# An eight-core audio tower: token choice and table clearing handed from VectorE to GpSimd, under new issue orders on every engine

## What was changed

- GpSimd instead of VectorE clears zk and zq at the start and sets the ones in zk.
- For pairs 0 to 2 the choice of tokens moves: ScalarE copies the spread weights out of PSUM, GpSimd makes the comparisons in 12 steps, PE sums them by matmuls with a column of ones, ScalarE copies the ranks, GpSimd forms the mask, multiplies and adds. Pair 3's choice stays on VectorE. The output store of pairs 0 to 2 waits for GpSimd.
- The bundled steps of PE (attention scores and values, experts up and down, second attention's values) become steps of their own, and the constant matmuls can go to any bank.
- All four orders and FILLS are replaced; the diff shows their ends.

```diff
-PE_ATTEND = [x for n in range(18) for x in ([f"sc{n}"] if n < 16 else []) + ([f"pv{n - 2}"] if n >= 2 else [])]
+PE_ATTEND, PE_WEIGHED = [f"sc{n}" for n in range(16)], [f"pv{n}" for n in range(16)]
...
-PE_EXPERTS = [x for e in range(E + 2) for x in ([f"z{e}"] if e < E else []) + ([f"o{e - 3}", f"o{e - 2}"] if e > 2 and e % 2 else [])]
+PE_UPS, PE_DOWNS = [f"z{e}" for e in range(E)], [f"o{e}" for e in range(E)]
...
-PE_VALUES = [x for k in range(CHUNKS + 1) for x in ([f"pv{k - 1}"] if k else []) + ([f"pt0_{k}", f"pt1_{k}"] if k < CHUNKS else [])]
+PE_TURNED, PE_VALUES = [f"pt{m}_{k}" for k in range(CHUNKS) for m in range(2)], [f"pv{k}" for k in range(CHUNKS)]
...
+POOL_CHOOSE = [f"{what}{n}" for n in range(4) for what in ("less", "same")] + ["before", "kept", "taken", "fed", "out"]
...
 PE_ORDER = """
...
-route:2 ffz0:2 idle:3.27 ffz1:2 idle:3.13 ffo:2 spread:1 ffT:2 idle:3.7 val:3.0 idle:3.8 val:3.1 idle:3.7 val:3.2
-idle:3.16 val:3.3 idle:3.7 val:3.4 idle:3.8 val:3.5 idle:3.7 val:3.6 idle:3.8 val:3.7 idle:3.7 val:3.8 idle:3.8
-val:3.9 idle:3.9 val:3.10 spread:2 val:3.11 idle:3.38 val:3.12 idle:3.8 val:3.13 idle:3.7 val:3.14 idle:3.8 val:3.15
-idle:3.7 val:3.16 idle:3.7 y1T:3 idle:3.3 yn1T:3 idle:3.6 proj1:3 idle:3.36 h3T:3 idle:3.7 route:3 ffz0:3 ffz1:3
-spread:3 ffo:3 ffT:3
...
+idle:3.3 val:2.14 idle:3.7 val:2.15 idle:3.13 vw:2.7 idle:3.10 y1T:2 idle:3.12 spread:1 idle:3.4 yn1T:2 idle:3.114
+proj1:2 idle:3.57 h3T:2 idle:3.7 route:2 idle:3.3 ffz0:2 idle:3.10 spread:2 idle:3.10 ffz1:2 idle:3.1 cn:0 idle:3.6
+ffo:2 idle:3.6 ffT:2 idle:3.6 val:3.0 idle:3.19 val:3.1 idle:3.25 vw:3.0 val:3.2 idle:3.7 val:3.3 idle:3.7 vw:3.1
+idle:3.34 val:3.4 idle:3.7 val:3.5 idle:3.7 vw:3.2 val:3.6 idle:3.7 val:3.7 idle:3.10 cn:1 idle:3.8 vw:3.3 val:3.8
+idle:3.7 val:3.9 idle:3.7 vw:3.4 idle:3.18 val:3.10 idle:3.14 val:3.11 idle:3.7 vw:3.5 idle:3.3 val:3.12 idle:3.7
+val:3.13 idle:3.7 vw:3.6 idle:3.49 val:3.14 idle:3.7 val:3.15 idle:3.7 vw:3.7 idle:3.8 y1T:3 idle:3.1 cn:2 idle:3.1
+yn1T:3 idle:3.6 proj1:3 idle:3.32 h3T:3 idle:3.7 route:3 ffz0:3 idle:3.4 ffz1:3 idle:3.9 spread:3 idle:1.2 ffo:3
+idle:1.7 ffT:3
...
 DVE_ORDER = """
-nt:0 sc:0 ng:0 fk:0 frow:0.1 frow:0.3 frow:0.5 nt:1 lc:0.0 frow:0.7 lc:0.1 yn:0 sc:1 h1:0 ng:1 lg:0 G:0 yn:1 h1:1 nt:2
-lg:1 G:1 mx:0 nh:0 fq:0 mx:1 max:0.0 sc:2 nh:1 max:0.1 max:0.2 fq:1 max:0.3 max:0.4 ng:2 yn:2 max:0.5 max:0.6 h1:2
-lg:2 G:2 nt:3 max:0.7 sc:3 mx:2 ng:3 nh:2 yn:3 max:1.0 max:1.1 h1:3 lg:3 max:1.2 max:1.3 G:3 max:1.4 max:1.5 max:1.6
-ba:0 max:1.7 bn:0 mx:3 nh:3 max:2.0 yn:4 h1:4 max:2.1 lg:4 G:4 max:2.2 max:2.3 ba:1 max:2.4 bn:1 max:2.5 max:2.6
-max:2.7 mx:4 nh:4 max:3.0 max:3.1 max:3.2 max:3.3 max:3.4 max:3.5 ba:2 bn:2 max:3.6 max:3.7 lk:0 ch:0.0 ch:0.1 ch:0.2
-ch:0.3 ch:0.4 ch:0.5 ch:0.6 ch:0.7 ch:0.8 ch:0.9 ch:0.10 ch:0.11 ch:1.0 ch:1.1 ba:3 ch:1.2 ch:1.3 ch:1.4 ch:1.5 ch:1.6
-ch:1.7 ch:1.8 ch:1.9 bn:3 ch:1.10 ch:1.11 ch:2.0 ch:2.1 ch:2.2 ch:2.3 ch:2.4 ch:2.5 ch:2.6 ch:2.7 ch:2.8 ch:2.9
-ch:2.10 ch:2.11 ch:3.0 ch:3.1 ch:3.2 ch:3.3 ch:3.4 ch:3.5 ch:3.6 ch:3.7 ch:3.8 ch:3.9 ch:3.10 ch:3.11 rest:0
+nt:0 sc:0 ng:0 fk:0 frow:0.1 frow:0.3 lc:0.0 nt:1 frow:0.5 frow:0.7 lc:0.1 yn:0 sc:1 h1:0 ng:1 lg:0 G:0 yn:1 h1:1 nt:2
+lg:1 G:1 mx:0 nh:0 fq:0 mx:1 max:0.0 max:0.1 nh:1 sc:2 fq:1 max:0.2 max:0.3 yn:2 ng:2 h1:2 max:0.4 max:0.5 max:0.6
+max:0.7 lg:2 G:2 nt:3 sc:3 mx:2 ng:3 nh:2 yn:3 max:1.0 max:1.1 max:1.2 h1:3 lg:3 max:1.3 G:3 max:1.4 max:1.5 max:1.6
+ba:0 bn:0 mx:3 nh:3 max:1.7 max:2.0 max:2.1 yn:4 max:2.2 h1:4 max:2.3 lg:4 G:4 max:2.4 max:2.5 ba:1 max:2.6 max:2.7
+bn:1 mx:4 nh:4 max:3.0 max:3.1 max:3.2 max:3.3 max:3.4 ba:2 max:3.5 max:3.6 bn:2 max:3.7 lk:0 ba:3 bn:3 ch:3.0 ch:3.1
+ch:3.2 ch:3.3 ch:3.4 ch:3.5 ch:3.6 ch:3.7 ch:3.8 ch:3.9 ch:3.10 ch:3.11 rest:0
...
 POOL_ORDER = """
...
-kept:2.2 hf:4 kept:2.3 gains:3 rests:3.0 rests:3.1 kept:2.4 kept:2.5 order:0 kept:2.6 kept:2.7 kept:3.0 h3:2 kept:3.1
-keep:3 hr:2 kept:3.2 residual:2 kept:3.3 kept:3.4 kept:3.5 kept:3.6
...
+kept:2.2 gains:3 rests:3.0 rests:3.1 residual:1 kept:2.3 kept:2.4 kept:2.5 kept:2.6 kept:2.7 kept:3.0 po:0.0 po:0.1
+hr:2 kept:3.1 po:0.2 po:0.3 po:0.4 po:0.5 po:0.6 po:0.7 h3:2 po:0.8 po:0.9 po:0.10 po:0.11 po:1.0 po:1.1 po:1.2
+kept:3.2 keep:3 po:1.3 po:1.4 kept:3.3 po:1.5 po:1.6 po:1.7 kept:3.4 po:1.8 po:1.9 kept:3.5 po:1.10 po:1.11 po:2.0
+residual:2 po:2.1 kept:3.6 po:2.2 po:2.3 po:2.4 po:2.5 po:2.6 po:2.7 po:2.8 po:2.9 po:2.10 po:2.11
...
-POOL_CONSTANTS = 4
+POOL_CONSTANTS = 12
 POOL_CLEARED = 9
 MIDDLE_KNOWN = 12
-FIRST_CONSTANTS = 27
-DVE_CONSTANTS = 41
-PROJECTIONS_KNOWN = 36
+FIRST_CONSTANTS = 24
+DVE_CONSTANTS = 38
+PROJECTIONS_KNOWN = 33
...
+        later = zq[:].rearrange("p h r -> p (h r)").bitcast(F32)[:, 3 * T:3 * T + TP]
         all_ones = zq[:].rearrange("p h r -> p (h r)").bitcast(F32)[:, 2 * T:3 * T]
         taken = sb("taken", [TP, PAIRS, 4])
+        late_zk = zk[:].rearrange("p h r -> p (h r)").bitcast(F32)[0:TP]
+        late_zq = zq[:].rearrange("p h r -> p (h r)").bitcast(F32)[0:TP]
+        routed = late_zk[:, 0:(PAIRS - 1) * (2 * T + 4)].rearrange("p (i c) -> p i c", i=PAIRS - 1)
+        compared = late_zk[:, (PAIRS - 1) * (2 * T + 4):(PAIRS - 1) * (2 * T + 4) + 2 * T].bitcast(BF16).rearrange("p (n j) -> p n j", n=4)
+        equals = late_zk[:, (PAIRS - 1) * (2 * T + 4) + 2 * T:(PAIRS - 1) * (2 * T + 4) + 3 * T].bitcast(BF16).rearrange("p (n j) -> p n j", n=4)
+        ranked = sb("ranked", [TP, PAIRS - 1, 4])
+        one_b = ones[:].bitcast(BF16)[0:TP, 1:2]
...
-                sp.wait_ge(*dve_c.of("ch11", i))
+                sp.wait_ge(*(dve_c.of("ch11", 0) if i == PAIRS - 1 else pool_c.of("out", i)))
...
-                def step(n):
-
-                    if n < 16:
-                        scores(n)
-                    if n >= 2:
-                        values(n - 2)
-
-                return step
+                return scores, values
...
-                def step(e):
-
-                    if e < E:
-                        up(e)
-                    if e > 2 and e % 2:
-                        for late in (e - 3, e - 2):
-                            pe.wait_ge(*pool_f.of(f"hp{late}", n))
-                        down(e - 3)
-                        down(e - 2)
-
-                return step
+                def downs(e):
+
+                    for late in (e, e + 1):
+                        pe.wait_ge(*pool_f.of(f"hp{late}", n))
+                    down(e)
+                    down(e + 1)
+
+                return up, downs
...
+            def ranks(i):
+
+                pe.wait_ge(*pool_c.of("before", i))
+                for n in range(4):
+                    t, u = n // 2, n % 2
+                    parts = [compared[:, m + u, TP * t:TP * t + TP] for m in (0, 2)] + [equals[:, n]]
+                    for m, part_ in enumerate(parts):
+                        last = pe.matmul(bank(i)[0:TP, RANKS_AT + n:RANKS_AT + n + 1], part_, one_b, start=m == 0, stop=m == 2)
+                last.then_inc(*pe_ranked.step("ranks"))
...
+            def any_bank(b):
+
+                return bank(b) if b < 4 else (ps_v, ps_x, ps_y, ps_u)[b - 4]
+
             def stand_in(b, many):
 
 
                 for _ in range(many):
-                    pe.matmul(bank(b)[:, 0:STAND_IN], still[:, 0:P], still[:], start=True, stop=True)
-
-            def stand_by(_, many):
+                    pe.matmul(any_bank(b)[:, 0:STAND_IN], still[:, 0:P], still[:], start=True, stop=True)
+
+            def stand_by(b, many):
 
 
                 for _ in range(many):
-                    pe.matmul(ps_y[:, 3 * P:4 * P], still[:, 0:P], still[:, 0:P], start=False, stop=False, skip_group_check=True)
+                    pe.matmul(any_bank(b)[:, 3 * P:4 * P], still[:, 0:P], still[:, 0:P], start=False, stop=False, skip_group_check=True)
...
+            def ranks(i):
+
+                act.wait_ge(*pe_ranked.of("ranks", i))
+                act.copy(ranked[:, i], bank(i)[0:TP, RANKS_AT:RANKS_AT + 4]).then_inc(*act_ranked.step("ranks"))
+
+            def spread_rows(i):
+
+                act.wait_ge(*pe_route.of("spread", i))
+                act.wait_ge(*pe_a.of("zT7", PAIRS - 1))
+                act.copy(routed[:, i], bank(i)[0:TP, 0:2 * T + 4]).then_inc(*act_spread.step("spread"))
...
+            for z in (zk, zq):
+                pool.memset(z[:].bitcast(F32), 0.0).then_inc(const_pool, 1)
+            pool.wait_ge(const_pool, POOL_CONSTANTS - 1)
+            pool.memset(zk[:, :, 12:15], 1.0).then_inc(const_pool, 1)
...
             def order_tokens(_):
 
                 pool.wait_ge(*pe_a.of("zT7", PAIRS - 1))
-                pool.memset(zq[:].rearrange("p h r -> p (h r)").bitcast(F32)[:, 0:3 * T], 1.0).then_inc(*order_known.step("all"))
+                pool.memset(zq[:].rearrange("p h r -> p (h r)").bitcast(F32)[:, 0:4 * T], 1.0).then_inc(*order_known.step("all"))
+                pool.wait_ge(*order_known.of("all", 0))
                 for t in range(2):
```

(76 more changed lines are left out.)

156 lines of the change are left out of this document (84 added, 72 removed), and 12 rows, old and new, of the table FILLS.

## The computation

```python
h = tok(x)                                   # tanh layers, then a 15-tap filter of stride 2: 375 -> 188 tokens
h = h + attn0(layernorm(h))                  # causal attention, 32 heads of 2
h = h + moe(layernorm(h))                    # 16 experts, top 2, layernorm
h = h + attn1(layernorm(h))                  # 8 heads of 8; each row keeps its 56 largest scores of 188
# the last block, _L1_ffn_ref:
    weights = (jnp.einsum('bsd,do->bso', x, wr) + br)[..., 0]
    k = max(1, int(CAPACITY * s))
    kk = k - 1 if k > 1 else 1
    _, idx = jax.lax.top_k(weights, k)
    sel_idx = idx[:, :kk]
    sel = jnp.take_along_axis(x, sel_idx[:, :, None], axis=1)
    h = jax.nn.gelu(jnp.einsum('bkd,dh->bkh', sel, w1) + b1)
    y = jnp.einsum('bkh,hd->bkd', h, w2) + b2
    w_sel = jnp.take_along_axis(weights, sel_idx, axis=1)
    y = y * w_sel[..., None]
    processed = jnp.zeros_like(x).at[batch_idx, sel_idx].set(y)
    return processed + x
```

## Where the time went without the edit

| | before |
|---|---|
| time, median of 3 (range) | 595.05 us (594.55 to 596.25) |
| profiled execution, span of its slowest core (core 5) | 590.5 us |
| spans of the 8 cores | 585.4 to 590.5 us |
| mean granted clock of the two dies | 0.893 and 0.890 |
| VectorE busy | 498.9 us (84%), x2474 |
| PE busy | 507.1 us (86%), of it 107.1 and 28.2 us on matmuls of L1244 and L1250 with constant data |
| ScalarE busy | 400.2 us (68%) |
| GpSimd busy | 179.6 us (30%), x230 |

### One profiled run, no edit

How to read it: one execution, slowest core, us unless ns; L and a number is a source line. 1 busy time by engine, 2 the same in 40 slices (tenths; PEclk the granted TensorE clock), 3 DMA queues, 4 the chain that set the end, 5 groups by cost and what they waited for, 6 DMA issues and landing times.

```text
span 590.5 us, 17157 instructions; the slowest of 8 cores (585.4 to 590.5 us)
## 1 busy us (share of the span) xinstructions
PE 507.1 (86%) x4909; PEld 339.1 (57%) x4909; DVE 498.9 (84%) x2474; ACT 400.2 (68%) x1008; POOL 179.6 (30%) x230
## 2 busy tenths in 40 slices
...
## 3 DMA queue, kind: packets, MB, share of 16 engines
...
...
## 4 chain that ended last, share of the span: by engine, by line
PE 33%; DVE 27%; issue 22%; ACT 9%; SPq 3%; DMA 3%; POOL 2%; DVEq 0%; ACTq 0%; POOLq 0%
DVE w_s L2241 13%; DVE m L2236 8%; PE ps_s L1244 7%; PE ps_s L957 4%; SPq L683 3%; PE ps_y L971 2%; DMA hg<-gT 2%; DVE m L2224 2%; PE ps_vx L1151 2%; PE ps_s L832 2%; PE ps_y L860 1%; PE ps_s L841 1%; POOL hp L1735 1%; ACT e L1402 1%; PE ps_u L1137 1%
## 5 line engine op out<-in xcount | busy, mean ns | idle before, releaser
L2241 DVE MATCH_REPLACE8 w_s<-m,w_s 128x188 f32<-128x188 f32 x672 | 219.7, 334 | 0.0
L2236 DVE MAX8 m<-w_s 128x8 f32<-128x188 f32 x576 | 165.9, 337 | 0.3 <-DVE qk0s L1956 0.2
L1244 PE MATMUL ps_s<-still 128*128 128x256 bf16 x835 | 107.1, 282 | 1.6 <-DVE still L1873 1.6
L1735 POOL TENSOR_TENSOR hp<-hr,hg 128x376 f32<-128x376 f32 (+1 forms) x80 | 65.6, 830 | 92.4 <-ACT hr L1439 51.0
L1244 PEld LDWEIGHTS ps_s<-still 128*128 128x128 bf16 x835 | 83.1, 101 | 17.3 <-issue 5.3
L1402 ACT ACTIVATE e<-ps_s 128x992 f32<-128x992 f32 x64 | 62.7, 996 | 3.6 <-PE ps_y L864 2.8
L1740 POOL TENSOR_TENSOR e_s<-e_s,w_s 128x564 f32<-128x564 f32 x31 | 42.7, 1379 | 67.5 <-ACT w_s L1530 67.5
L957 PE MATMUL ps_s<-hn1T,pack_up 128*128 128x376 f32 (+1 forms) x160 | 60.2, 474 | 1.1 <-ACT gT L1430 0.9
L2241 DVE MATCH_VALUE_LOAD w_s<-m,w_s 128x8 f32 x672 | 50.1, 75 | 4.3 <-ACT e_s L1518 4.1
L1538 ACT COPY pt<-ps_u 128x380 f32<-128x380 f32 x64 | 30.1, 470 | 34.5 <-PE ps_u L1139 34.3
L1439 ACT ACTIVATE hr<-ps_s,pack_down 128x376 f32<-128x376 f32 (+1 forms) x80 | 39.0, 510 | 12.8 <-PE ps_s L957 11.0
...
## 6 DMA issues: line engine op xcount, KB each, us to landing
...
```

The costliest lines, as they stand in the source:

```text
L1244: pe.matmul(bank(b)[:, 0:STAND_IN], still[:, 0:P], still[:], start=True, stop=True)
L1735: pool.tensor_tensor(hp[:, e % RING, c], hr[:, e % RING, c], hg[:, q, c], ALU.mult).then_inc(*pool_f.step(f"hp{e}"))
L2236: dve.max(m8[:, k, t, :], w_s[:, k, t, :]).then_inc(*dve_t.step(f"k{k}r{r}m{t}"))
L2241: dve.match_replace(w_s[:, k, t, :], m8[:, k, t, :], w_s[:, k, t, :], NEG)\
```

## A guess before measuring

Bound by a start where VectorE mostly waits for PE and ScalarE, then by VectorE's selection, with a tail of about 25 us; 595.05 - 0.7 (moved work) - 1.5 (orders) gives about 592.8 us, range 588 to 597 us.

## On the chip

New time over old: 1.0035, so close to no change.

The changed kernel takes 596.12 us (median of 14 runs) beside 595.12 us for the kernel before (14 runs as well): a ratio of 1.0035, with a 95% interval from 1.002 to 1.005. It is slower by a third of a per cent, 2.1 us by the ratio and 1.0 us between the medians.

The account below looks back on a forecast made before the run.

Parts of the forecast that it names:

- the tail behind the selection: After the selection: a last latency chain of about 25 us through all engines, delayed about 0.3 us by the choices.
- the moved work: Choices of pairs 0 to 2 in the tail and clearing at the start, taken off VectorE: worth about 0.7 us.
- the new issue orders: Orders with PE's bundles split, gaining more in the start than after it: 1.5 us, a fifth or so of VectorE's gaps.
- The way to the other side: GpSimd's late rank steps stall PE in the tail, reordered start holds VectorE up: 599 us; slower given 0.22.

## Afterwards

### Why the prediction was wrong

It forecast 592.8 us, faster by 2.3 us. The kernel took 596.12 us beside 595.12, a ratio of 1.0035: slower, by 2.1 us by the ratio and 1.0 us between the medians.

The main cause of the outcome is PE's new order for the last pair: more constant matmuls (fillers, whose result nothing uses) than PE has waits there, so that real products which were ready stood behind them. They turned a gain into a loss. VectorE's selection of the largest scores ends 6.6 us earlier than before (554.4 and 561.0 us, medians of 8 cores), and the tail from there to VectorE's last operation takes 34.6 us where it took 23.1. The largest single piece is a group of 49 constant matmuls on PE ahead of the last chunk's transposes: they were due at 562.6 and started at 567.3 us. With that group cut to 7 and nothing else touched the kernel took 591.67 us, and its ratio to before fell from 1.0035 (1.002 to 1.005) to 0.9974 (0.9946 to 1.0003). With two steps of GpSimd and ScalarE also moved, it made 594.98 us with the 49 and 590.61 us with 7: 4.4 us for 42 matmuls. With the surplus constant matmuls taken out all through the last pair, 135 in all, and no other order touched, it took 590.79 us beside 594.68 for before, a ratio of 0.9916 (0.9884 to 0.9949, 4 runs). A filler costs nothing only while the engine would wait anyway. Before, PE's waits for ScalarE's copies of the transposed weights (pt) were its largest; they are the slack in which fillers are free (PE's waits on core 5: what waited for what, us in total, times, longest us):

```profile
PE ps_u L1137 <- ACT pt L1538: 15.6, 7, 8.2
PE ps_vx L1151 <- ACT pt L1538: 13.4, 8, 4.9
PE ps_u L1089 <- ACT y L1551: 8.4, 1, 8.4
```

After, the same view has 1.3 and 1.2 us for these:

```profile
PE ps_u L1152 <- ACT pt L1568: 1.3, 4, 0.5
...
PE ps_vx L1166 <- ACT pt L1568: 1.2, 3, 0.5
```

No wait of PE's is longer than 2.0 us any more, and ScalarE's waits for the last of PE's transposes (ps_u) ahead of those copies rose from 34.3 to 45.9 us.

Point by point:

- The prediction took the tail behind the selection as a latency chain of about 25 us that the choices of tokens for pairs 0 to 2 delay by 0.3 us, and had no other term for it. This is the step that failed. That these choices sat in VectorE's gaps was right. But the tail was taken as given, while the change rewrote it on every engine. It grew by 11.5 us (medians of 8 cores), in these parts on core 5, where it grew by 9.9: the last exponential and subtraction 4.1 us later behind the selection, since ScalarE's queue had chunk 6's copies ahead of it and PE was late with them; the group of 49 constant matmuls 4.3 us; two more groups of them, 4 and 9, among the last products 1.1 us (that stretch, from the last normalization to pair 3's choice, went from 9.1 to 10.2 us, and to 8.6 with the two groups left out); the sum of pair 2's ranks 0.3 us; 0.1 us in between.
- It put the moved work (the choices and the clearing of the tables) at 0.7 us: 0.3 for the choices in the tail and 0.4 for the clearing at the start. Both gaps were read as delay alone, but hardly any of either went away in the changed kernel: from PE's product to the last normalization 0.31 us became 0.18, and from ScalarE's first copy to VectorE's reduction 0.43 stayed 0.44. With the moved work under the orders of before, and the rank steps behind the selection, the selection ended 0.6 us earlier (560.4 us), the tail was 1.8 us longer, and the kernel took 594.68 us beside 594.68 for before (0.9978 to 1.0022). So no gain shows, but 0.7 us is 0.12% and lies inside that interval; the runs cannot tell it from nothing.
- It put the new issue orders at 1.5 us, since VectorE has little idle time once the selection runs. Up to the selection's end they were worth more, about 6.0 of the 6.6 us, if the 0.6 us that the moved work alone brought are taken off (they are well within the spread of the cores). Which part of the orders brought them was not tested: the fillers, the splitting of PE's bundled steps and the higher granted clock came together. VectorE's idle time up to there fell from 82.6 to 77.1 us on core 5, about half of it in the first 120 us (66.1 to 63.6 us), where the first attention output is normalized at 55.2 and not at 59.2 us. The forecast sized this term, a fifth or so of the gaps in two stretches, by a guess, about a quarter of what the traces show. The sign of the whole was then decided behind the selection, where no term stood for the orders at all.
- The way to the other side that was named, GpSimd's rank steps late in its queue and PE stalling for pair 2's ranks, was the right kind of trouble on the wrong engine. PE sums pair 2's ranks in 0.66 us without a stall; it waited once for ranks, 1.0 us for pair 1's, in the last pair's products. Moving GpSimd's chunk ahead of the rank steps, and ScalarE's exponential with it, brought 1.1 us with the 49 fillers cut to 7 (591.67 to 590.61 us), and left the kernel at 594.98 us with them. How dear that kind of trouble can be another placing showed: with the orders of before and the rank steps that wait for PE's sum and ScalarE's copy ahead of subtractions, GpSimd sat 18.46 us and the kernel took 612.39 us. The Trainium skill says in "TensorE: Matmul & The Clock Gate", section "Architectural detail: the array is 16× 32×32, not 1× 128×128", that the queues of ScalarE and VectorE are strictly first in, first out, and GpSimd's too within each of its processors. This trace agrees for GpSimd: a subtraction whose operand was ready at 545.66 us ran at 560.53 us.

What stays open: with all surplus fillers of the last pair gone the tail still takes 27.4 us against 23.1. All of it lies ahead of the end of VectorE's last subtraction, 5.3 us behind the selection and not 1.0. The queues of GpSimd and ScalarE and PE's later chunks share this; it was not divided further.
